# One resident ring of eight tiles in a loop on TensorE, PSUM freed by banks, the diagonal first

**Profiler page.** One profiled execution on the slowest core, in us unless ns is written; L12 is line 12 of the kernel. 1 busy time (PEld: TensorE's weight loads), 2 busy tenths in 40 slices (PEclk: granted clock), 3 DMA queues, 4 the chain that ended last, 5 costly groups with the idle time before them and its releaser, 6 DMA issues.

```text
span 1055.0 us, 37290 instructions; the slowest of 8 cores (1035.2 to 1055.0 us)
## 1 busy us (share of the span) xinstructions
PE 797.2 (76%) x17269; PEld 694.6 (66%) x17269; DVE 759.6 (72%) x457; ACT 70.1 (7%) x122; POOL 498.0 (47%) x912
## 2 busy tenths in 40 slices
PE   8976677667796786767777867687677768999990
PEld 6866677667776776767676857686677666544440
DVE  4788977877757787877777777778878753466771
ACT  3410000000000000000000000000000010200000
POOL 3578767755535465455555655455646630000000
PEclk9989989997767779998998898889998988999996
DMA  9999999999969999999999899989999999099998
GB/s 290 324 332 331 323 308 326 331 308 324 326 205 327 326 323 331 330 330 324 327 325 327 303 335 328 330 287 345 342 320 333 308 308 347 26 289 328 368 352 318
DMA packets 42589, 331.45 MB, mean 314 GB/s; under 512 B 4834, under 2 KB 5218, under 8 KB 6082
## 3 DMA queue, kind: packets, MB, share of 16 engines
q1 hardware_dynamic: 39024, 295.00, 82.4%
q10 hardware_dynamic: 3410, 34.07, 9.2%
HBM read 295.35 MB, written 33.70 MB: 312 GB/s over the span
## 4 chain that ended last, share of the span: by engine, by line
PE 73%; issue 22%; DMA 1%; DVE 1%; ACT 0%; DVEq 0%; SPq 0%
PE ps L995 57%; PE ps L1182 10%; PE ps L1008 2%; DMA early<-band 1%; PE ps L1039 1%; PE ps L1057 1%; PE ps L1033 1%; DVE ring_own L954 0%; PE ps L1140 0%; PE ps L1086 0%; DVE shared L862 0%; PE ps L1120 0%; PE ps L1098 0%; DVEq L345 0%; ACT col L754 0%
## 5 line engine op out<-in xcount | busy, mean ns | idle before, releaser
L995 PE MATMUL ps<-early 128*64 128x65 f32 x16384 | 605.2, 240 | 224.7 <-issue 224.6
L995 PEld LDWEIGHTS ps<-early 128*64 128x64 f32 x16384 | 587.4, 154 | 243.9 <-issue 243.8
L815 DVE TENSOR_REDUCE ring_own<-early 128x64 f32<-128x2048 f32 x256 | 582.8, 2286 | 198.6 <-DMA early<-band 195.4
L667 POOL TENSOR_TENSOR col_sum<-col_sum,ring_own 64x64 f32<-64x64 f32 (+7 forms) x544 | 167.7, 308 | 299.5 <-DVE ring_own L815 255.8
L609 POOL TENSOR_TENSOR ring_own<-early,const 32x1024 f32<-32x1024 f32 x64 | 184.5, 2902 | 32.4 <-issue 17.5
L726 ACT ACTIVATE stage<-ps 128x1040 f32<-128x1040 f32 x32 | 33.3, 1039 | 762.9 <-PE ps L995 762.9
L824 DVE TENSOR_REDUCE far_sum<-ring_own 32x64 f32<-32x2048 f32 x32 | 72.8, 2277 | 0.8
L596 POOL TENSOR_TENSOR shared<-shared,stage 128x512 f32<-128x512 f32 x62 | 72.6, 1192 | 0.0
L1182 PE MATMUL ps<-ring_own,mixer 128*128 128x512 f32 x96 | 41.6, 593 | 0.4 <-DVE ring_own L954 0.4
L954 DVE SCALAR_TENSOR_TENSOR ring_own<-ps,row_sum,stage 128x1024 f32<-128x1024 f32 x24 | 29.7, 1280 | 12.7 <-PE ps L1182 12.7
L1182 PE MATMUL ps<-early,mixer 128*128 128x512 f32 x80 | 35.0, 594 | 0.0
(11 more groups left out here) (166 smaller groups left out, 225.7 us busy)
## 6 DMA issues: line engine op xcount, KB each, us to landing
early<-band SPq DMA_DIRECT2D x256, 1032.0 KB, 9.5
strips_out<-ring_own ACTq DMA_DIRECT2D x9, 2048.0 KB, 26.2
ring_own<-strips_in SPq DMA_DIRECT2D x6, 2048.0 KB, 18.6
early<-strips_in SPq DMA_DIRECT2D x5, 2048.0 KB, 11.9
strips_out<-early ACTq DMA_DIRECT2D x4, 2048.0 KB, 29.3
strips_out<-ring_own ACTq DMA_DIRECT2D x4, 1024.0 KB, 17.1
strips_out<-early ACTq DMA_DIRECT2D x4, 512.0 KB, 3.4
const<-const_f SPq DMA_DIRECT2D x1, 838.5 KB, 6.9
```

What stands on the lines that cost most here:

```text
L667: last = nc.gpsimd.tensor_tensor(to, to, part_sum[lo:hi, t % sums, h:end], ALU.add)
L815: nc.vector.tensor_reduce(part_sum[:, t % sums].rearrange("p h c -> p c h"), rows_of(s, e), AX.XYZ, ALU.add).then_inc(summed, 1)
L995: last = mm(regions(q)[lane:lane + WIDE, m // BANK_REGIONS, m % BANK_REGIONS], chunk(s, e, k, False), chunk(s, e, k, True), start=i == 0 a ...
```

**Timings so far.**

| what | value |
|---|---|
| time, median of 3 runs | 1057.63 us (1056.59 to 1066.38) |
| profiled execution, its own time | 1057.01 us, span 1055.0 us |
| TensorE matmul busy | 797.2 us (76%) |
| VectorE / GpSimd / ScalarE busy | 72% / 47% / 7% |
| chain that ended last | PE 73%, issue 22% |
| L995, Gram matmuls | 605.2 us busy, 224.7 us idle before, of it 224.6 "issue" |
| DMA queue q1 | 295.00 MB, 82.4% of the engines' span |
| DMA queue q8, kind "instruction" | 135 packets, 2.21 MB, 0.8% |
| GB/s in 40 slices of 26.4 us | 320 to 330 in most of the band stage; 205 in the slice from 290 us; 26 in that from 897 us |

**Computes.**

```python
def _layer(x, weights, bias):                 # x: (1, 16, 2048, 2048) f32
    v = _gn(x)                                # (v - mean) / sqrt(var + 1e-5) of 8 groups
    Y = None
    for i, blocks in enumerate(PARTITIONS):   # 15 partitions of the axes i0, i1, o0, o1
        Yi = _basis_apply(v, weights[i], blocks, eye_n, ones_n)   # einsum(..., 'co') / denom
        Y = Yi if Y is None else Y + Yi
    return x + Y + jnp.sum(bias)

for L in range(4):
    x = _layer(x, weights[L], bias[L])
```

**Modification.** TensorE's program for tiles 0 to 15 stays written out. Its program for tiles 16 to 255 is now a loop of 30 rounds, whose body is the eight tiles of an octet. As a body is the same in every round, all these octets use the same four banks of PSUM, and the waits count down: TensorE takes a slot's 16 from v_in, which starts again from zero, and tells the others by a new semaphore, landed. ScalarE copies the octet out bank by bank, each as soon as the octet's last tile has gone through it, and TensorE waits for a free bank four times in an octet's first tile. The diagonal's products stand between tiles 15 and 16, and the zero matmuls ahead of four octets are gone. VectorE's constants for the diagonal move from tile 20 to tile 6.

```diff
--- before.py
+++ after.py
@@ -47,14 +47,12 @@
 PAIR_SLOTS = 4
 TILE_SLOTS = 2 * PAIR_SLOTS
 KEPT_UNITS = 5
-DIA_OCTET = 9
+DIA_OCTET = 1
 PLACE_FROM = 8
 BY_STRIP = 2
 BY_HALF = 2
 EDGE_STEP = 12
-WARM_UP = 16
 WARM_START = 40
-WARM_OCTETS = (5, 10, 16, 22)
 ROWS = 6 * CH
 FEATS = 5 * CH
@@ -328,7 +326,9 @@
     KEPT_GROUPS = 4 * KEPT_UNITS
     KEPT_ROWS = COLS * KEPT_GROUPS
     turned_banks = (OCTET_GROUPS // 4, (KEPT_GROUPS - OCTET_GROUPS) // 4)
-    kept_tiles = len(turned_banks) * OCTET
+    turn_octets = len(turned_banks)
+    kept_tiles = turn_octets * OCTET
+    BANKS = REGIONS // BANK_REGIONS
     BANK = min(512, n)
     strip_banks = n // BANK
...
@@ -445,13 +445,18 @@
 
         def regions(q):
 
-            half = ps[:, q % 2 * 4:q % 2 * 4 + 4, 0:BANK_REGIONS * (WIDE + 1)]
+            first = 0 if q == 1 else 4
+            half = ps[:, first:first + 4, 0:BANK_REGIONS * (WIDE + 1)]
             return half.rearrange("p b (m w) -> p b m w", m=BANK_REGIONS)
 
         def turned_groups(q, b):
 
 
-            return ps[:, (q + 1) % 2 * 4 + b, 0:4 * BLK].rearrange("p (k w) -> p k w", k=4)
+            return ps[:, q * 4 + b, 0:4 * BLK].rearrange("p (k w) -> p k w", k=4)
+
+        def staged_by(q):
+
+            return q + 1 if q < turn_octets else turn_octets + BANKS * (q - turn_octets + 1)
 
         late = slice(late_range * REGIONS, (late_range + late_octets) * REGIONS)
...
@@ -574,7 +580,7 @@
 
                 got = stage[:, q % 2].rearrange("p (m e) w -> p m e w", e=2)
                 total = gram_all.rearrange("p (m e) w -> p m e w", e=2)
-                pool.wait_ge(gram_staged, q + 1)
+                pool.wait_ge(gram_staged, staged_by(q))
                 rows = row_sum[:, q * REGIONS:(q + 1) * REGIONS].rearrange("p (m e) -> p m e", e=2)
                 for e in range(2):
...
@@ -599,7 +605,7 @@
             def mask_far(r):
 
                 lo = HALF * (r % PARTS)
-                pool.wait_ge(v_in[0], 16 * (r + 1))
+                pool.wait_ge(landed, r * OCTET + 1)
                 if r:
                     pool.wait_ge(far_summed, r)
...
@@ -715,17 +721,33 @@
                                                     turned_groups(q, k // 4)[:, k % 4, lo:lo + COLS * k], ACT.Copy)
                 last.then_inc(strip_kept, 1)
 
+            def stage_banks(q):
+
+
+
+                if q >= 2:
+                    act.wait_ge(gram_added, q - 1)
+                by_bank = stage[:, q % 2].rearrange("p (b m) w -> p b m w", m=BANK_REGIONS)
+                for b in range(BANKS):
+                    if b < BANKS - 1:
+                        act.wait_ge(bank_done, (BANKS - 1) * (q - turn_octets) + b + 1)
+                    else:
+                        act.wait_ge(gram_done, OCTET * (q + 1))
+                    nc.scalar.activation(by_bank[:, b], regions(q)[:, b], ACT.Copy).then_inc(gram_staged, 1)
+                    if q < octets - 1:
+                        act.wait_ge(gram_staged, staged_by(q) - BANKS + b + 1)
+                        act.sem_inc(bank_free)
+
             for q in range(octets):
-                if q < len(turned_banks):
+                if q < turn_octets:
                     for t in range(q * OCTET, (q + 1) * OCTET):
                         keep(t)
-
-                act.wait_ge(gram_done, OCTET * (q + 1))
-                if q >= 2:
-                    act.wait_ge(gram_added, q - 1)
-                nc.scalar.activation(stage[:, q % 2].rearrange("p (b m) w -> p b m w", m=BANK_REGIONS),
-                                     regions(q), ACT.Copy).then_inc(gram_staged, 1)
-                if q == DIA_OCTET // 2:
+                    act.wait_ge(gram_done, OCTET * (q + 1))
+                    nc.scalar.activation(stage[:, q % 2].rearrange("p (b m) w -> p b m w", m=BANK_REGIONS),
+                                         regions(q), ACT.Copy).then_inc(gram_staged, 1)
+                else:
+                    stage_banks(q)
+                if q == DIA_OCTET - 1:
 
                     act.wait_ge(dia_loaded, 16)
                     act.wait_ge(dia_cleared, 1)
@@ -736,7 +758,7 @@
                         nc.scalar.activation(dia2s[:, 0:nb, 3 * CH + first:4 * CH + first], dia_in[:, :, :], ACT.Copy,
                                              scale=sign * weight).then_inc(dia_built, 1)
                     nc.scalar.activation(dia2s[:, nb:, 3 * CH:], dia2[:, nb:, :], ACT.Copy, scale=weight).then_inc(dia_built, 1)
-                if q == DIA_OCTET:
+                if q == turn_octets:
                     act.wait_ge(dia_multiplied, 1)
                     nc.scalar.activation(dia_cov[:, 3 * CH:], dia_acc, ACT.Copy).then_inc(dia_cov_done, 1)
...
@@ -825,7 +847,7 @@
                         far_sum[lo:lo + HALF].rearrange("p h c -> p c h"),
                         far_rows[lo:lo + HALF].rearrange("p (o w i) -> p w o i", o=2, w=WIDE), AX.XY,
                         ALU.add).then_inc(far_summed, 1)
-                if t == 20:
+                if t == 6:
                     dve.wait_ge(const_in, 16)
                     dve.wait_ge(dia_loaded, 16)
...
@@ -987,16 +1009,44 @@
         @block.tensor
         def _(pe):
             mm = nc.tensor.matmul
-            def tile(t):
-
-                (q, i), s, e = divmod(t, OCTET), t // 2 % PAIR_SLOTS, t % 2
-                for k in range(CHUNKS):
-                    m, lane = k // COLS, k % COLS * WIDE
+            def take(s):
+
+
+
+                pe.wait_ge(v_in[s], 16)
+                pe.nop().then_inc(v_in[s], -16)
+                pe.nop().then_inc(landed, 1)
+
+            def chunks(q, i, s, m):
+
+                for k in range(COLS * m, COLS * m + COLS):
+                    lane = k % COLS * WIDE
                     last = mm(regions(q)[lane:lane + WIDE, m // BANK_REGIONS, m % BANK_REGIONS],
-                              chunk(s, e, k, False), chunk(s, e, k, True),
+                              chunk(s // 2, s % 2, k, False), chunk(s // 2, s % 2, k, True),
                               start=i == 0 and m % BANK_REGIONS == 0,
                               stop=i == OCTET - 1 and m % BANK_REGIONS == BANK_REGIONS - 1)
+                return last
+
+            def tile(q, i, s):
+
+                for m in range(REGIONS):
+                    last = chunks(q, i, s, m)
                 last.then_inc(gram_done, 1)
+
+            def tile_by_banks(q, i, s):
+
+
+
+                for b in range(BANKS):
+                    if i == 0:
+                        pe.wait_ge(bank_free, 1)
+                        pe.nop().then_inc(bank_free, -1)
+                    for m in range(b * BANK_REGIONS, (b + 1) * BANK_REGIONS):
+                        last = chunks(q, i, s, m)
+                    if b == BANKS - 1:
+                        last.then_inc(gram_done, 1)
+                    elif i == OCTET - 1:
+                        last.then_inc(bank_done, 1)
 
             def turn(t):
 
@@ -1018,36 +1068,36 @@
             pe.wait_ge(const_in, 16)
 
 
-            for t in range(tiles):
+            for t in range(kept_tiles):
                 q, i = divmod(t, OCTET)
-                if i == 0 and q >= 2:
-
-                    pe.wait_ge(gram_staged, q - 1)
-                if i == 0 and 0 < q <= len(turned_banks):
+                if i == 0 and q:
 
                     pe.wait_ge(strip_kept, t)
-                if i == 0 and q == DIA_OCTET + 1:
-
-                    pe.wait_ge(dia_built, 5)
-                    for b in range(dia_blocks):
-                        last = mm(dia_acc, dia2s[:, b], dia2[:, b], start=b == 0, stop=b == dia_blocks - 1)
-                    last.then_inc(dia_multiplied, 1)
-                    pe.wait_ge(dia_cov_done, 1)
-                if i == 0 and q in WARM_OCTETS:
-
-                    for _ in range(WARM_UP):
-                        mm(ps[:, 4 * (q % 2), BLK:512], warm[:, 0:BLK], warm, start=True, stop=True)
-                pe.wait_ge(v_in[t % TILE_SLOTS], 16 * (t // TILE_SLOTS + 1))
-                if q >= len(turned_banks):
-                    tile(t)
-                elif q:
-
-                    tile(t)
+                take(t % TILE_SLOTS)
+                if q:
+
+                    tile(q, i, t % TILE_SLOTS)
                     pe.wait_ge(gram_staged, q)
                     turn(t)
                 else:
                     turn(t)
-                    tile(t)
+                    tile(q, i, t % TILE_SLOTS)
+
+
+            pe.wait_ge(dia_built, 5)
+            pe.wait_ge(gram_staged, turn_octets)
+            for b in range(dia_blocks):
+                last = mm(dia_acc, dia2s[:, b], dia2[:, b], start=b == 0, stop=b == dia_blocks - 1)
+            last.then_inc(dia_multiplied, 1)
+
+
+            pe.wait_ge(strip_kept, kept_tiles)
+            pe.nop().then_inc(bank_free, BANKS)
+            with pe.Fori(0, octets - turn_octets):
+                for i in range(OCTET):
+                    take(i)
+                    tile_by_banks(turn_octets, i, i)
```

(12 more changed lines are left out.)

**Forecast.** TensorE, waiting for code, was taken to pace the band until 860 us, with the DMA the next limit. Gains of 28 + 6 + 15 less 4 made 45 us, forecasting 1,012 us, range 998 to 1,036.

**Effect.** New time over old: 0.9666, so faster.

The changed kernel takes 1021.57 us (1018.39 to 1024.44), where the kernel before, run beside it, took 1058.39 us: a ratio of 0.9666, 95% interval 0.9629 to 0.9703. It is faster by 3.3%, inside the range of 998 to 1,036 us and 10 us above the 1,012 us that were predicted. The profiled execution has a span of 1019.6 us; the cores have 1006.6 to 1019.6 us and granted clocks of 0.942 to 0.979. In a few executions the cores of one die ran at a lower granted clock and took longer; the ratios in this document leave these out, the medians do not.

What follows compares the result with a forecast made beforehand.

Steps and rivals of the forecast that it cites:

- the stops of about 2.2 us after each 128 matmuls: In the band, TensorE's stops were read as waits for code: 6.5 us for two tiles, of which about 4.3 us matmuls.
- A body that fits stays: In the band, if the loop's body stays in the engine, 832 us for 860, and 2 MB less code, some 6 us.
- the other side: Body over 1,024 instructions fetched anew in 30 rounds, each jump back losing a packet, 6.5 us: 1,240 us; chance of slower 0.12.
- The DMA sets the pace next: In the band, a TensorE without stops meets the DMA at once, at 330 GB/s instead of an average of 320.
- the band's term: Until 860 us: 270.5 MB and about 4 MB beside it at 330 GB/s, 28 us, plus 6 us for less code.
- TensorE's lag: At the band's end, TensorE finishes at 881.4 us, after VectorE's last start at 859.7; keeping up gains some 15 us.
- The stop for the diagonal: Near 290 us, the slice at 205 GB/s; its gain was counted within the band's 832 us for 860.
- The loop's start and new waits: A cost of 4 us taken off the gains for starting TensorE's loop and for its new waits.
- The freeing by banks: ScalarE, 7% busy, copies PSUM out bank by bank; claimed to cost nothing that ends last.

**Why the prediction was right, and where its sum was off.**

**The main cause: TensorE waited for its own program.** The prediction read the stops of about 2.2 us after each 128 matmuls as waits for packets of code, and it held: these stops were the main cost that the change removed. With the loop alone written out again, and all else of the change kept, the kernel took 1100.73 us where the kernel before beside it took 1083.18, ratio 1.0171 (1.0092 to 1.0251), against 0.9666 (0.9629 to 0.9703) with the loop. The instruction queue brought 137 packets in place of 18, and the stops came back after 124 to 126 matmuls instead of 128, as the packets, now with more other instructions in them, would have it. The gain is the loop's; PSUM by banks, the diagonal's place and the missing matmuls on zeros do not make the kernel faster without it. The packets fit TensorE's program as well: it ran 34,538 matmuls and weight loads in the kernel before, which is about 135 times 256, and 135 packets were brought.

The Trainium skill, "Advanced Engine Details and Errata", section "ISA Cache", gives lines of 16 KB or 256 instructions. The trace agrees: 2.21 MB came in 135 packets, and a stop stood after 256 instructions. "Runtime: NRT & Kernel Launch", section "Instruction fetch mechanics", of the Trainium skill calls the cost of crossing such a block "mostly hidden". Here it isn't: beside a DMA at a share of 0.94 to 0.97, the kernel before had 106 such stops for 135 packets, 224.6 us in all, 2.1 us each.

**A body that fits stays.** The prediction made this its condition, and gave 0.12 to the other side, on which the body is fetched anew each round and each jump costs 6.5 us more than the kernel before. One octet, 4.1 packets (119 packets more for 29 more bodies when written out), stayed. With a body of two octets, 8.2 packets, the other side came true in kind: 162 packets, and 1150.28 us against 1083.18, ratio 1.0621 (1.0532 to 1.0709). Its price was smaller than said: the 14 waits at the jumps are 6.1 us each, but the time above the kernel before is 67 us, 4.8 us per jump, and above the written-out program 3.5 us.

The same two pages of the Trainium skill give TensorE 128 KB of instruction store, which the second puts at 2,048 instructions. Both runs agree with that: about 67 KB is kept, and 134 KB is not. The first page also says "Only 2 cache lines!", and the second warns of jumps out of a window of two pages. For TensorE the measurement decides against that: a loop of 4.1 packets ran 30 rounds with 18 packets fetched in the whole program.

**The DMA sets the pace next.** It was said that a TensorE without stops meets the DMA at once, at 330 GB/s. From 200 to 820 us it was 333 on the slowest core (320 before), at a share of 0.97. A transfer took 22.2 us to land where it had taken 9.5, and TensorE waited 182.1 us for tiles to land. So the greater part of the 224.6 us of stops came back as waits for data, and the band became only 19 us shorter.

**The step that failed is the size of the band's term in the sum.** The sum, 45 us, was 35.4 in the profiled executions (1055.0 to 1019.6 us), and its misses partly cancel: the band fell short by 15 us and TensorE's lag gave 5 us more. The terms:

- The band, sized 34 us (28 for the rate, 6 for code no longer moved), gave 19.2 us (VectorE's last reduction starts at 840.5 us in place of 859.7). This is the term that was mis-sized, by 15 us, and three things make that up. 4 us were a slip: the band lasts from 4 to 860 us, and I set 860 us beside the new duration. Some 2 us are the rate, 329 GB/s from 4 to 840 us where the sum took 330. Some 8 us are bytes: 836 us at 329 GB/s are 275 MB, and the sum had 270.5 + 4 - 2 = 272.5. The code did fall by 1.9 MB in this stage, but the first 2 MB load for the strips is now issued at 827 us, ahead of the last band tiles' landing, where it was issued at 858 us.

  That the rate came out so near is in part luck. The stop for the diagonal was said to be gained, and it was moved, not removed: at 82 us TensorE does the diagonal's matmuls for 5.5 us after a wait of 2.05 us for ScalarE's copy, and the DMA falls to 240 GB/s from 78 to 104 us. That costs 7.3 us of the 333 GB/s, where the slice at 205 GB/s near 290 us had cost some 9.8. Over 60 to 200 us the rate is 312, a lack of 140 x 21 / 333 = 8.8 us, and the first 56 us lack 2.1 us more. The long stretch, at 333 in place of 330, gave most of this back.
- TensorE's lag behind the last tile, sized 15 us, was worth 20.0: it fell from 21.9 to 1.9 us.
- The loop's start and new waits, sized -4, are -3.8, but at another place, so the match is luck: from TensorE's last tile to the end it is 177.2 us in place of 173.4. GpSimd now ends after TensorE, and the last row sums hold TensorE for 2.2 us at 847 us.

What makes this dip at 80 us is only in part known. With one of the diagonal's 24 blocks the rate there was 275 GB/s in the mean of the cores, where the changed kernel had 232 on the same chip and 267 in its first batch, and the time, 1036.84 against 1040.62 us (ratios 0.9625 and 0.9631), isn't told apart. Passing four tiles on to VectorE and GpSimd before the diagonal changed nothing that could be measured (1040.02 us): TensorE itself then held the slots.

**The freeing by banks** was said to cost nothing that ends last. Half of PSUM serves 30 octets now, and the waits for a free bank are small: in the first tile of an octet TensorE waited 29.5 us in 27 times, 1.1 us each, where it waits 0.95 us for data at the other tiles (182.1 us in 192 times). They are not in the sum.

**What to carry to other kernels.**

If an engine stops for a few us after every 256 instructions, and the profile names nobody, look at the instruction queue: if its packets times 256 are the engine's own instructions (here 135 packets and 34,538 instructions), it is that engine's code. Beside a busy DMA the long written-out program ran here at 6.5 us for a packet whose matmuls need 4.3. A loop cured it because its whole body stayed in the store (4.1 packets did, 8.2 did not, and that was worse than no loop), so make the body as short as the static rings allow, even if one half of PSUM must serve every round. Don't expect the sum of the stops back: find what sets the pace next, here the DMA, and take the gain from its rate. And a stop that is moved is not removed: count what it empties in its new place.

**What the runs showed of the hardware that was not expected.**

- A loop that doesn't fit costs more than the same program in a line: with a body of two octets the kernel took 1150.28 us, written out 1100.73 us on the same chip. Each jump back took 6.1 us, and by the count of packets (9.9 per round for a body of 8.2) some 1.7 per round were fetched for nothing.
- The granted clock rose without any matmuls to keep it up. From 200 to 820 us its mean over the cores is 0.88 of full speed in the kernel before, which ran 16 matmuls on zeros ahead of four octets, and 0.98 in the changed kernel, which has none. With the changed kernel's body written out it was 0.83. So the lower clock went along with stops of 1.3 to 3.6 us after every two tiles, and the higher one with pauses of about 1 us after each tile. In the changed kernel a slower clock would have had slack, as TensorE waited 182.1 us for data; that the clock gave none of the gain was not tried by itself.
- The same kernel before took 1058, 1083 and 1077 us in three batches of runs. The change was measured in the first and the third, and its ratios, 0.9666 and 0.9631, lie within each other's interval.
